# Splitting the eight-matmul filler blocks of a transformer layer's attention loop into two steps of four

### What is the reference?

```python
x = x + attn(layernorm(x))      # causal softmax(q k^T / 8) v, then @ Wproj + bproj
x = x + ffn(layernorm(x))       # h @ W^T + b + (h @ V_r) @ C^T, rank 32
```

### Which lines change?

The projection (a2) and the FFN (c) each compute two halves of 512 columns with eight accumulating matmuls. The new `yield` ends a filler's step after the fourth matmul, so that each half takes two steps. No instruction is added or removed. The number of steps of a2 goes from 3 to 5 and of c from 7 to 9.

```diff
@@ gen_C1a2: projection
                 for kc in range(KC):
                     mmp = P.op("pe", lambda e, kc=kc, aoTv=aoTv, pdst=pdst, half=half:
                                e.matmul(pdst,
...
                                         start=(kc == 0), stop=(kc == KC - 1)),
                                waits=w0 if kc == 0 else [],
                                sig="pe")
+                    if kc == 3:
+                        yield
                 m_x2 = P.op("dve", lambda e, i2=i2, i3=i3, half=half, pdst=pdst, mmp=mmp:
```

### What did one profiled run look like?

The page is one execution under the profiler, slowest core; times in us unless marked ns, Lnnn a source line. Parts: engine busy times, 40 slices in busy tenths (PEclk is TensorE's granted clock), DMA queues, the critical chain, the costliest instruction groups (busy, mean ns, idle before and its releaser), DMA issues.

```text
span 858.0 us, 10495 instructions; the slowest of 8 cores (838.1 to 858.0 us)
## 1 busy us (share of the span) xinstructions
PE 660.1 (77%) x3433; PEld 284.7 (33%) x3433; DVE 288.4 (34%) x717; ACT 329.0 (38%) x449; POOL 183.8 (21%) x304
## 2 busy tenths in 40 slices
PE   0399999999047687778788887879888888667766
PEld 0144444444033323333333333323333333232322
DVE  2543435302023524344342323332232232433342
ACT  0141413231003455634645546475747475300000
POOL 2000000000105532533222224130312222311401
PEclk9999999999555579889989899989899899878678
DMA  8990200000960000010010100101000000111001
GB/s 162 216 216 30 74 26 25 1 0 1 141 122 32 1 0 26 1 50 25 25 50 1 49 25 26 50 1 50 0 25 26 25 26 1 49 50 49 25 25 50
DMA packets 15125, 38.13 MB, mean 44 GB/s; under 512 B 3401, under 2 KB 3425, under 8 KB 15073
## 3 DMA queue, kind: packets, MB, share of 16 engines
q1 hardware_dynamic: 7457, 25.79, 8.8%
q0 software_dynamic: 7616, 11.67, 8.7%
HBM read 39.68 MB, written 8.39 MB: 56 GB/s over the span
## 4 chain that ended last, share of the span: by engine, by line
PE 61%; DVE 13%; issue 8%; ACT 7%; POOL 6%; DMA 4%; DVEq 1%; SPq 0%; POOLq 0%; ACTq 0%
PE ps_sc L251 12%; PE ps_pv L403 12%; PE ps_pv L276 6%; PE ps_sc L420 6%; PE ps_w L624 4%; PE ps_w L549 4%; PE ps_bf L235 4%; ACT xf_a L429 4%; PE ps_pv L624 4%; POOL xf_a L440 3%; DVE wq_a L488 3%; PE ps_sc L549 3%; DMA xf_a<-wffn 3%; ACT xnt_a L429 3%; POOL xnt_a L440 2%
## 5 line engine op out<-in xcount | busy, mean ns | idle before, releaser
L429 ACT ACTIVATE xf_a<-ps_sc 128x1024 bf16<-128x1024 f32 (+1 forms) x192 | 165.9, 893 | 129.0 <-PE ps_sc L420 128.7
L420 PE MATMUL ps_sc<-q_fm,k_fm 64*128 64x512 bf16 (+3 forms) x640 | 121.5, 399 | 59.7 <-ACT xf_a L429 37.9
L429 ACT ACTIVATE xnt_a<-ps_sc 128x1024 bf16<-128x1024 f32 (+3 forms) x128 | 111.7, 898 | 132.3 <-PE ps_sc L420 129.3
L403 PE MATMUL ps_pv<-xf_a,v_on 128*66 128x512 bf16 (+3 forms) x384 | 114.2, 394 | 7.1 <-POOL xf_a L440 2.8
L251 PE MATMUL ps_sc<-xnt_a,wq_a 128*128 128x512 bf16 x512 | 115.1, 384 | 0.9 <-DVE xnt_a L317 0.9
L440 POOL TENSOR_TENSOR xf_a<-xf_a,tri_sb 128x128 bf16<-128x128 bf16 x152 | 60.3, 425 | 192.4 <-ACT xf_a L429 192.4
L420 PEld LDWEIGHTS ps_sc<-q_fm,k_fm 64*128 64x128 bf16 x640 | 31.5, 95 | 150.9 <-issue 147.7
L440 POOL TENSOR_TENSOR xnt_a<-xnt_a,tri_sb 128x128 bf16<-128x128 bf16 x104 | 41.4, 425 | 182.8 <-ACT xnt_a L429 182.8
L403 PE MATMUL ps_pv<-xnt_a,v_on 128*66 128x512 bf16 (+3 forms) x256 | 77.1, 394 | 4.4 <-POOL xnt_a L440 1.5
L251 PEld LDWEIGHTS ps_sc<-xnt_a,wq_a 128*128 128x128 bf16 x512 | 50.0, 99 | 60.1 <-issue 3.9
L480 DVE RECIPROCAL recips<-ps_bf 128x4 f32<-128x4 bf16 x64 | 11.7, 183 | 168.2 <-PE ps_bf L470 164.9
(11 more groups left out here) (65 smaller groups left out, 597.9 us busy)
## 6 DMA issues: line engine op xcount, KB each, us to landing
xf_a<-x SPq DMA_DIRECT2D x32, 512.0 KB, 3.9
y<-xf_a SPq DMA_DIRECT2D x16, 512.0 KB, 2.7
wq_a<-wqkv POOLq DMA_DIRECT2D x3, 2048.0 KB, 39.2
wq_a<-wproj POOLq DMA_DIRECT2D x1, 2048.0 KB, 19.3
xf_a<-wffn POOLq DMA_DIRECT2D x4, 512.0 KB, 25.7
bias_a<-bqkv POOLq DMA_DIRECT2D x1, 512.0 KB, 55.9
bias_a<-bffn POOLq DMA_DIRECT2D x1, 512.0 KB, 58.9
bias_a<-bproj SPq DMA_DIRECT2D x1, 512.0 KB, 6.8
```

Source lines behind the costliest of these rows:

```text
L403: e.matmul(ps_pv[hd][0:66, off * 128:512], v_on[:, ki2, 66 * hh:66 * hh + 66], chunkpair(cp)[:, hd * 512:hd * 512 + ncol], start=st, stop=sp),
L420: e.matmul(ps_sc[:, pp * 1024 + hd * 512 + off * 128: pp * 1024 + hd * 512 + 512], k_fm[hp:hp + 64, hc, ki * 128:(ki + 1) * 128], q_fm[hp: ...
L429: e.activation(chunkpair(cp).rearrange("p (a n) -> p a n", a=2) [:, :, 0:ncol], ps_sc[:, pp * 1024:(pp + 1) * 1024] .rearrange("p (a n) -> ...
```

### How fast was the old version?

| | |
|---|---|
| time, median of 3 runs | 859.22 us (858.91 to 859.71) |
| profiled execution: time, span | 859.61 us, 858.0 us |
| spans of the 8 cores | 838.1 to 858.0 us |
| TensorE (PE) busy | 660.1 us, 77% of the span |
| ScalarE (ACT) busy | 329.0 us, 38% |
| VectorE (DVE) busy | 288.4 us, 34% |
| chain that ended last | PE 61%, DVE 13%, issue 8%, ACT 7%, POOL 6% |

### Faster or slower?

The changed kernel took 846.9 us against 859.73 us before, as medians of all runs: 12.8 us less.

What follows compares the result with a forecast made beforehand. The prediction took TensorE to hold the path in the attention loop, so only its idle time could be gained. Block 3 -7, block 2 +1 and block 1 about 0 gave -6 us: 853 us, range 844 to 861 us.

Steps and rivals of the forecast that it cites:

- as forecast (1.4 and 0.5 us): Filled pair of block 3: both waits for the ps_w drain go, about 1.4 us, and some 0.5 us of ScalarE waits.
- Block 3, put at -7 us: Attention loop, block 3: four filled pairs lose their drain waits and some ScalarE waits; -7 us in all.
- Stalls by carried-over layernorms in block 2, put at +8 us: Block 2: two steps spill into the next pair, where layernorm ScalarE operations wait for DVE statistics; three times, +8 us.
- a forecast of -10: Block 2: about 2.5 us saved in each of its four filled pairs, -10 us.
- A longer drain of the filler queue at the end of blocks 1 and 2, put at +3 us each: Ends of blocks 1 and 2: more left-over steps drained, in block 1 14 instead of 7; +3 us each.
- The row given as the precedent in block 1: Projection half carried over at 403.35, then TensorE 2.69 us behind ScalarE; claimed as block 1 already showing the layernorm stall.
- block 1, put at about 0: Block 1: six spilled steps part b from the pair's start, -2.5 us; longer drain, +3 us; about 0.
- the forecast of +1: Block 2 stalls +8 us, filled pairs -10 us and longer drain +3 us give +1 us; block 1 about 0.
- The tail, put at 0 because its order is kept: Tail after the blocks: like phase A it keeps its order, so no term in the sum.

### Why was the prediction right about the way, and half as large as the result?

It forecast 853 us, 6 us less than before; measured were 12.8 us less (859.73 to 846.9), within its range. The typical core gained what was forecast: the median of all core spans fell from 847.5 us (88 spans in 11 runs of the kernel before) to 840.9 us (80 spans in 10 runs of the changed one). The time is that of the slowest core, and its span fell from 857.5 to 845.4 us as the median of these runs.

The main cause of the gain in the loop is what the prediction named: which step a half block begins at. (A pair of heads runs in steps; P·V matmuls come after every odd one, and one piece of filler after each.) The split makes a half two steps long, so every half of the FFN and the projection begins at an odd step, behind four P·V matmuls of 1.05 us. These cover the 0.69 us drain, the DVE instruction that reads the half before out of `ps_w`, the one PSUM tile that all halves share. In a filled pair of block 3, one with FFN and projection work, two drain waits of 0.69 us went and 0.5 us of waits for ScalarE with them, as forecast (1.4 and 0.5 us), and the pair fell from 27.0 to 25.1 us. Two runs show that neither the smaller blocks nor the distance does it. With the halves left whole at eight matmuls and an empty step behind each, such pairs took 24.9 us at the same granted clock of 0.93, and the kernel 830.86. With the halves split but begun at even steps in block 3, three drain waits of 0.62 to 0.69 us came back in each pair, the pairs took about 27.9 us and the kernel 861.4, no better than before.

- **Block 3, put at -7 us.** Right for its four filled pairs, which lost 1.7 to 2.0 us each, 7.4 us. The block lost only 4.8 us, as its first pair grew by 4.0 us with work carried over from block 2. With the split in block 3 alone, where nothing is carried over, the block lost 8.9 us and the kernel took 845.38 us.
- **Stalls by carried-over layernorms in block 2, put at +8 us.** The FFN and the projection no longer fit in a pair of 12 steps, so the layernorm's end runs in the next pair and was to stall ScalarE there three times. The mechanism is there, but not all in block 2: three times ScalarE waits 2.45 us for statistics, and TensorE 3.40 us behind it, twice in block 2 and once in the first pair of block 3. The first of the three pairs meant has another wait, of TensorE for a drain, 2.63 us. The three pairs grew by 3.3, 3.4 and 3.9 us, +10.6. The four filled pairs of block 2 gave 2.2, 2.4, 4.6 and 4.5 us, -13.7 against a forecast of -10; part of that is work that the next pair took over. With the layernorm's end moved three steps later, block 2 fell by 7.0 us and the kernel to 839.65; part of that is a POOL wait that went away too.
- **A longer drain of the filler queue at the end of blocks 1 and 2, put at +3 us each.** Wrong, by a misreading of the code, and the description of the kernel has the same mistake: `drain_fillers`, which empties the queue, stands behind the loop over the blocks, so nothing is drained between blocks. What is left over runs in the next block's first pair, beside the two short fillers queued for that pair. The row given as the precedent in block 1, a projection half at 403.35 us and the 2.69 us wait after it, lies in block 2's first pair (402.7 to 420.9 us on that core) and shows just this. That pair grew by 6.5 us in block 2 and by 4.0 in block 3, and block 1, put at about 0, shrank by 7.4: mostly work that moved. Blocks 1 and 2 together with the first pair of block 3 come to about +1.4 us (-7.4 + 4.8 + 4.0), near the forecast of +1; that the sum fits although this term was wrong is luck.
- **The tail, put at 0 because its order is kept.** This is the term that failed. The blocks lost 7.4 us by the medians of the cores, near the 6 forecast, but on the slowest core the tail fell from 111.5 to 103.5 us with the same instructions, at a granted clock of 0.82 instead of 0.76. On that core the blocks gave 5.1 us of the profile's 12.6 and the tail 8.0. Before, the eight tails took 101.9 to 111.5 us, and the slowest core had the longest; after, all took 103.5 to 103.7. Nothing of the split is needed for such a gain: the kernel before with 1.27 us of DVE work added ahead of the tail had a longest tail of 108.6 us and became 5.3 us faster. The clock differs with where the tail's work falls; why all eight tails of the changed kernel come out alike was not looked into.

The Trainium skill says in "TensorE: Matmul & The Clock Gate", Part 1, that the gate's monitor runs freely, so that one kernel can have more or fewer slow matmuls from run to run; the tails of 101.9 to 111.5 us for the same work on eight cores of one run agree, and the eight equal tails of the changed kernel show that such a spread need not appear.

Of the 12.8 us, then, some 5 to 7 are the covered drains and what they cost elsewhere, and the rest is the slowest core's tail.

Open: why the whole halves leave the clock at 0.97 in block 3 of some cores while the split ones have 0.89 to 0.91, and what the stall in block 2 costs by itself.

### What carries over to other kernels?

When filler work is cut into finer steps, look first at where each piece then falls in the rhythm of the main loop: here one step of shift decided between 25.1 and 27.9 us a pair, while pieces of four and of eight matmuls took 25.1 and 24.9 us at the same clock. Count the steps against the slots, and read from the code where the surplus goes; a piece that slips into the next pair can bring a waiting instruction ahead of the engine that feeds the loop. On eight cores compare stages by the median of the cores and then look at the slowest one apart, for a part of the gain can be the clock in a stage that the change doesn't touch.

### What did the runs show of the hardware?

Adding 1.27 us of work on the path made the kernel 5.3 us faster, since no core kept the tail of 111.5 us, at a granted clock of 0.76, that the slowest core had before; the longest was 108.6 us, at 0.78. Each granted clock in that tail is a mixture of the two levels, 1.2 and 2.4 GHz, and eight matmuls took 3.59 us at the lower one (granted clock 0.50 from 749.60 to 753.20 us of the changed kernel) and 1.90 us at the higher (1.00 from 753.50 to 757.10 us):

```profile
749.63 3.59 PE L626 MATMUL ps_pv<-wq_a,xn_b 128*128 128x512 bf16 x8
...
753.48 1.90 PE L626 MATMUL ps_pv<-wq_a,xn_b 128*128 128x512 bf16 x8
```

Those two groups of the changed kernel's tail are the same work, one half after the other.
